# The order and the queues of the first loads: x, wqkv and the identity

**Profiler page.** How to read it: one execution, slowest core, us unless ns; L and a number is a source line. 1 busy time by engine, 2 the same in 40 slices (tenths; PEclk the granted TensorE clock), 3 DMA queues, 4 the chain that set the end, 5 groups by cost and what they waited for, 6 DMA issues and landing times.

```text
span 120.0 us, 2155 instructions; the slowest of 8 cores (117.7 to 120.0 us)
## 1 busy us (share of the span) xinstructions
PE 103.7 (86%) x834; PEld 87.4 (73%) x834; DVE 78.9 (66%) x178; ACT 57.4 (48%) x125; POOL 55.8 (47%) x50
## 2 busy tenths in 40 slices
PE   1900599999997999879999999999499999999990
PEld 1200298699542756469999999999399978899990
DVE  0037957496999977996638663579999766843311
ACT  4002588999991446577330323265930736223200
POOL 6000891195391999979796400522686900000000
PEclk9995557999999999999999999999958999999999
DMA  2999999960000030000000010000000000000011
GB/s 49 224 270 326 338 223 294 318 248 5 3 0 0 0 87 5 0 0 0 5 0 0 0 44 5 0 0 0 0 5 3 3 0 5 0 0 0 0 44 44
DMA packets 2762, 7.65 MB, mean 64 GB/s; under 512 B 448, under 2 KB 1088, under 8 KB 2496
## 3 DMA queue, kind: packets, MB, share of 16 engines
q1 hardware_dynamic: 2464, 6.73, 19.0%
q10 hardware_dynamic: 288, 0.79, 2.7%
HBM read 7.12 MB, written 0.26 MB: 62 GB/s over the span
## 4 chain that ended last, share of the span: by engine, by line
PE 73%; DVE 16%; DMA 7%; issue 2%; ACT 1%; SPq 0%; DVEq 0%
PE bank L1068 10%; PE bank L1070 10%; PE bank L1069 9%; DMA xin<-x 7%; PE bank L1413 6%; PE bank L1226 5%; PE bank L1083 3%; PE bank L1179 3%; PE bank L1077 3%; PE bank L1108 3%; DVE v_pad L303 2%; DVE rs_t L711 2%; PE bank L1124 2%; PE bank L1244 2%; PE bank L1103 2%; PE bank L1300 2%
## 5 line engine op out<-in xcount | busy, mean ns | idle before, releaser
L1068 PE MATMUL bank<-dn_hi,h_hi 128*128 128x256 f32 x40 | 11.5, 288 | 1.8 <-DVE h_lows L343 1.8
L1226 PE MATMUL bank<-q_heads,kT 128*128 128x512 f32 x24 | 12.1, 605 | 0.8 <-DVE attending L276 0.8
L1077 PE MATMUL bank<-cst,xn 128*128 128x128 f32 x22 | 5.0, 341 | 7.7 <-DVE xn L730 7.6
L1070 PE MATMUL bank<-dn_lo,h_hi 128*128 128x256 f32 x40 | 11.4, 284 | 0.0
L1069 PE MATMUL bank<-dn_hi,h_lows 128*128 128x256 f32 x40 | 11.3, 282 | 0.0
L631 ACT ACTIVATE h_hi<-bank 128x512 fp32r<-128x512 f32 x10 | 6.0, 599 | 10.9 <-PE bank L1070 9.0
L343 DVE SCALAR_TENSOR_TENSOR h_lows<-bank,h_hi 128x512 fp32r<-128x512 f32 x10 | 6.8, 687 | 6.7 <-ACT h_hi L631 6.7
L1077 PEld LDWEIGHTS bank<-cst,xn 128*128 128x128 f32 x22 | 2.8, 164 | 10.8 <-issue 6.9
L1068 PE MATMUL bank<-xT_hi,up_hi 128*128 128x256 f32 (+1 forms) x36 | 10.1, 281 | 0.0
L1069 PE MATMUL bank<-xT_hi,up_lo 128*128 128x256 f32 (+1 forms) x36 | 10.0, 279 | 0.0
L1070 PE MATMUL bank<-xT_lo,up_hi 128*128 128x256 f32 (+1 forms) x36 | 10.0, 278 | 0.0
(11 more groups left out here) (206 smaller groups left out, 329.0 us busy)
## 6 DMA issues: line engine op xcount, KB each, us to landing
up_f<-up_q SPq DMA_DIRECT2D x1, 1024.0 KB, 12.4
dn_f<-dn_q SPq DMA_DIRECT2D x1, 1024.0 KB, 16.9
wb_f<-wb SPq DMA_DIRECT2D x1, 896.0 KB, 9.9
wb_f<-wqkv ACTq DMA_DIRECT2D x2, 384.0 KB, 7.8
attending<-lora SPq DMA_DIRECT2D x1, 768.0 KB, 10.6
row<-rows SPq DMA_DIRECT2D x1, 576.0 KB, 14.1
xin<-x SPq DMA_DIRECT2D x2, 256.0 KB, 7.2
cst<-table SPq DMA_DIRECT2D x1, 372.5 KB, 9.3
```

Of the source, the lines that this page charges most:

```text
L1068: pe.matmul(ps, a_hi, b_hi, start=start, stop=False)
L1070: return pe.matmul(ps, a_hi, b_lo, start=False, stop=stop)
L1077: ins = pe.transpose(features(ps)[:, kt, j * P:(j + 1) * P], xn[:, t, kt * P:(kt + 1) * P], ident)
L1226: pe.matmul(S[i % 2][:, :], slot_keys(kT[:, g, :], sl), q_heads[:, g, h0:h0 + nh, QSLICE[sl]], start=True, stop=True).then_inc(s["scores_r ...
```

**Starting point.**

| what | value |
|---|---|
| time, median of 3 runs | 121.34 us (121.16 to 121.9) |
| time of the profiled execution | 121.8 us |
| span of the profiled execution, slowest core | 120.0 us (cores: 117.7 to 120.0) |
| TensorE busy | 103.7 us (86%) |
| VectorE busy | 78.9 us (66%) |
| ScalarE busy | 57.4 us (48%) |
| GpSimd busy | 55.8 us (47%) |
| chain that ended last, by engine | TensorE 73%, VectorE 16%, DMA 7%, ScalarE 1% |
| DMA wait on that chain | the load of x, 7% |
| granted TensorE clock of the slowest core, mean | 0.943 |

**Computes.**

```python
x = x + attn_a(layernorm(x), Wqkv, bqkv, Wout, bout, slopes)   # decaying linear attention, 16 heads of 16
x = x + ffn(layernorm(x), ...)                                 # 4-bit weights, scales per 64, LoRA of rank 16, relu
x = x + attn_b(layernorm(x), Wq, bq, ..., rand_matrix)         # rotary, sin/cos features of q and k
x = x + ffn(layernorm(x), ...)                                 # the same weights again
# x: (4, 512, 256) float32; Wqkv: (256, 768); hidden size of the ffn 1024
def layernorm(x, eps=1e-5):
    m, v = mean(x, -1), var(x, -1)
    return (x - m) / sqrt(v + eps)
# attn_a begins with  qkv = layernorm(x) @ Wqkv + bqkv
```

**Modification.** Both halves of wqkv are issued by SyncE, directly behind the two halves of x and ahead of the other constants and weights. The identity, which SyncE issued third, is now ScalarE's only transfer. A helper of ScalarE that loads a function table gets another name, since its old one hid the input `table`; its calls are the same. Nothing that is computed, and no wait, changes.

```diff
         def _(sp):
             sp.dma_start(xin[:, 0:2, :], x[:, 0:2, :]).then_inc(s["x_in0"], 16)
             sp.dma_start(xin[:, 2:4, :], x[:, 2:4, :]).then_inc(s["x_in1"], 16)
-            sp.dma_start(cst[:, C_IDENT:C_DELTA], table[:, C_IDENT:C_DELTA]).then_inc(s["ident_in"], 16)
+            sp.dma_start(qkv_f[:, 0, :], wqkv[:, 0, :]).then_inc(s["qkv_in0"], 16)
+            sp.dma_start(qkv_f[:, 1, :], wqkv[:, 1, :]).then_inc(s["qkv_in1"], 16)
             sp.dma_start(cst[:, C_DELTA:C_ALL], table[:, C_DELTA:C_ALL]).then_inc(s["table_in"], 16)
             sp.dma_start(lora_f, lora).then_inc(s["lora_in"], 16)
             sp.dma_start(vec[:], cols).then_inc(s["vec_in"], 16)
...
-            def table(nth, function):
+            def load_table(nth, function):
 
                 act.activation(table_test[:, nth:nth + 1], eps[:], function)
 
-            act.dma_start(qkv_f[:, 0, :], wqkv[:, 0, :]).then_inc(s["qkv_in0"], 16)
-            act.dma_start(qkv_f[:, 1, :], wqkv[:, 1, :]).then_inc(s["qkv_in1"], 16)
+            act.dma_start(cst[:, C_IDENT:C_DELTA], table[:, C_IDENT:C_DELTA]).then_inc(s["ident_in"], 16)
             act.wait_ge(s["eps_set"], 1)
-            table(0, ACT.Sqrt)
+            load_table(0, ACT.Sqrt)
```

More of the change, by code:

```diff
@@ L539, in _ @@
             act.activation(lora_r, lora_f, ACT.Copy).then_inc(s["lora_hi"], 1)
-            table(1, ACT.Exp)
+            load_table(1, ACT.Exp)
             act.wait_ge(s["vec_in"], 16)
@@ L608, in _ @@
             move_scores(9)
-            table(2, ACT.Sqrt)
+            load_table(2, ACT.Sqrt)
             deviations(2, 0, 2)
@@ L654, in _ @@
             act.activation(rs_y[:, 0:48], rs_t[:, 0:48], ACT.Sqrt).then_inc(s["norm_root"], 1)
-            table(3, ACT.Sin)
+            load_table(3, ACT.Sin)
             def sines(i):
```

**Effect.** Faster: a run takes 2.5% less time than it did.

The changed kernel took 118.28 us in the median of four runs (118.24 to 118.71), and the kernel before, in runs beside it, 121.43 us (121.16 to 121.9): a ratio of 0.9753 with a 95% interval of 0.9719 to 0.9787, 3.15 us less. The profiled execution took 118.24 us. Its slowest core spans 116.4 us, where the kernel before has 120.0, and its cores lie between 115.5 and 116.4 us, where they lay between 117.7 and 120.0.

The account below looks back on a forecast made before the run. The prediction took the arrival of x to bound the kernel at the change. From 121.34 us it took 2.2 for x's earlier arrival and added 0.1 for LoRA: 119.2 us, range 117.7 to 120.8 us.

Parts of the forecast that it names:

- x is the last transfer waited for on the chain, and all that it gains lies on the path: VectorE takes up the second half of x at 9.65 us, the chain's last transfer wait; all 2.0 to 2.3 us count.
- While x moves, about as much of wqkv moves as of x, 512 KB, which costs 2.0 to 2.3 us: Two queues on 16 transfer engines: removing 512 KB of wqkv ahead of x's completion, at 224 to 268 GB/s, saves 2.0 to 2.3 us.
- x complete at about 7.4 us: Load of x: its second half, taken up at 9.65 us before, would be complete at about 7.4 us.
- The two halves of wqkv land at about 8.5 and 10 us, near when ScalarE wants them: Load of wqkv behind x: lands at about 8.5 and 10 us; ScalarE wants it at 9.2 and 10.0 us.
- LoRA, at about 14 us, takes away a tenth or two: LoRA transfer: lands at about 14 us, read at about 13.9 us instead of 16.0; costs at most a tenth or two.
- The stretch in which TensorE begins its dense work at half clock moves and isn't shortened: Start of TensorE's dense work, at half clock: counted as moved, not shortened.
- The strongest argument for a slower kernel: a single queue starts slower than two, and wqkv lands near 14 us: Second half of wqkv late, ScalarE moves transposed x 1.7 us later: 123.0 us; chance of slower by over 1%: 0.05.

**Why the kernel is faster, and where the prediction fell short.**

The main cause is that x no longer moves beside wqkv. In the means of the eight cores VectorE took up the second half of x at 8.52 us before and at 5.37 us after, 3.15 us earlier; the last row of x had ended 3.33 us earlier, the first projection matmul came 3.31 us earlier, the first one of the next projection (q) 3.37, and the time fell by 3.15 us, from 121.43 to 118.28. With one half of wqkv put back on ScalarE's queue beside x, x was 1.57 us later and the time 1.56 us longer (119.84 us; by the ratios to the kernel before, 1.4), with no other wait on a transfer ahead of the projections. With LoRA's 768 KB beside x instead, and wqkv behind it, x came at 8.04 us and the time was 120.93 us: what delays x is data beside it, not wqkv as such.

It needed a second thing, which the change brings too: wqkv comes directly behind x, ahead of everything else. With only the identity moved, ahead of wqkv on ScalarE's queue, x was complete 1.7 us earlier than before (6.82 us), but ScalarE waited until 11.97 us for the second half of wqkv, and the kernel took 120.90 us against 121.50.

The points of the prediction:

- *x is the last transfer waited for on the chain, and all that it gains lies on the path.* Right: x came 3.15 us earlier in the mean and the time fell by 3.15 us. That the two are equal to the digit is luck: the mean of the eight spans fell by 2.84 us.
- *While x moves, about as much of wqkv moves as of x, 512 KB, which costs 2.0 to 2.3 us.* This is the step that failed, in its size. The transfer engines take turns by rows, not by bytes: with wqkv on its queue cut into rows of 1.5 KB instead of 3 KB, in the kernel before and with nothing else changed, the second half of x came at 7.36 us instead of 8.52. The trace records each row's packet: when the 64th, 96th and 128th row of x had ended, 39, 70 and 104 rows of wqkv had ended in the kernel before, in the mean of the cores, and 41, 73 and 106 with the rows cut in half; when the last of x's 256 rows had, 244 rows of wqkv, 732 KB, had ended and not 512 KB. x has 256 rows of 2 KB, and wqkv 256 rows of 3 KB. Row for row that is 768 KB beside x before, against the identity's 64 KB after, which the sum left at nothing: 704 KB less, and 721,000 bytes at the 224 to 268 GB/s of the profile take 2.7 to 3.2 us, an estimate. Measured: 3.15 us by VectorE's taking up x, 3.33 by the last row of x. The term was 2.2 us and should have been about 3, and the predicted time, 119.2 us, would have been 118.4.
- *x complete at about 7.4 us.* It was 5.53 us on the slowest core. That core's own gain, 4.1 us from 9.65, compares two executions with different slowest cores; the cores of the kernel before lay between 7.35 and 9.65 us, and those of the changed one between 4.80 and 5.77.
- *The two halves of wqkv land at about 8.5 and 10 us, near when ScalarE wants them.* Nearly right: on the slowest core the first half was there by 7.45 us and the second at 8.98, where ScalarE had waited 0.71 us for it. In the mean the second half is rounded from 9.00 us, and when the same kernel was run again from 9.61. x and wqkv now end close together: the chain that ended last goes through x's load in the first profile (4% of the span) and through wqkv's in the second (7%). So x still earlier would bring little; no run moves it far enough to show that.
- *LoRA, at about 14 us, takes away a tenth or two.* It landed earlier, at 12.99 us on the slowest core, but ScalarE now waits for it on all eight cores (0.75 to 2.23 us), where in the kernel before it waited on none. From the first q matmul to the end the cores of the kernel before took 100.0 to 100.2 us; in the changed one they took 100.1 to 101.2, some 0.6 more in the mean. The two cores with 101.2 are those with the earliest q matmuls, and on both of them, and on no other, TensorE waits 0.5 us for LoRA's low part (who waited for whom on one of the two: us in all, times, longest):

```profile
ACT h_lows L539 <- DMA attending<-lora: 1.6, 1, 1.6
...
PE bank L1155 <- DVE h_lows L781: 0.5, 1, 0.5
```

  The slowest core took 100.1 us, so the time of this execution hardly shows it. The rest of the 0.6 us was not followed.
- *The stretch in which TensorE begins its dense work at half clock moves and isn't shortened.* Right for the work: from the first projection matmul to the first of q it took 4.72 us before and 4.66 after, in the means. The low clock itself didn't move as a whole. On the slowest core it began between 9 and 12 us in both kernels, and was over some 3 us earlier in the changed one, which has 0.79 between 15 and 18 us where the kernel before has 0.50 (windows: first two rows before, last two after; the granted clock is the third figure from the right):

```profile
9.00:12.00 3.00, 0.23 (x1) 0.26 (x2) 2.24 (x12) 0.64 (x2) 0.00 (x0) 0.51 1.05 328
15.00:18.00 3.00, 3.00 (x15) 3.00 (x15) 1.51 (x3) 2.45 (x3) 3.00 (x4) 0.50 0.99 220
...
9.00:12.00 3.00, 1.85 (x8) 1.46 (x9) 2.34 (x4) 1.75 (x3) 2.85 (x5) 0.57 0.99 286
15.00:18.00 3.00, 3.00 (x12) 2.35 (x12) 1.46 (x2) 2.99 (x10) 0.00 (x0) 0.79 0.99 223
```

- *The strongest argument for a slower kernel: a single queue starts slower than two, and wqkv lands near 14 us.* It didn't come about: between 3 and 6 us the engines moved 233 GB/s, 224 before, and wqkv was there by 9.00 us in the mean.

The Trainium skill's page "DMA: Bandwidth & Descriptors", in the section "Queues, rings and completion order", says that each transfer engine goes round the queues that have work for it, a packet at a time, and that a packet is typically 9 to 17 descriptors. The traces agree on the turns and differ on their length. The turns are of one row here, whatever its length. In the kernel before, between the 32nd and the 112th row of x, the eight cores have the ends of 632 rows of x. A row of wqkv starts 1 to 4 ns before such an end 795 times, where any other distance as wide has some 150; another row of x does so 182 times, where any other distance has some 140. So after a row of x an engine nearly always took a row of wqkv. And with 128 rows of 3 KB beside its second half x came 1.45 to 1.57 us later, with 128 rows of 6 KB 2.67.

**What to carry to other kernels.**

Two queues filled at the start share the same engines, and each row of the one waits for about one row of the other, so what is wanted first stands alone at the head, or beside shorter rows (wqkv in rows half as long brought x 1.16 us earlier, though wqkv came later for it and the time was 121.26 us). Before you price such a move, compare row lengths, not sizes. Then ask what is waited for next: here x 1.7 us earlier with wqkv late gave 0.6 us, and x 3.15 us earlier with wqkv directly behind it 3.15.

**What the runs showed of the hardware that was not expected.**

A transfer's share of the engines goes with the length of its rows. In the kernel before, with wqkv in rows of 3 KB, no core waited for it, and its last row had ended at 8.64 us in the mean. In rows of 1.5 KB, with the same queue, order and bytes, beside the table, LoRA (rows of 6 KB) and the ffn's weights (8 KB), its last row ended at 11.64 us, and every core waited for its second half, 1.5 to 2.8 us, until 12.25 us in the mean.

A small transfer ahead on the other queue shields the first transfer beside it: with the identity's 64 KB in rows of 512 bytes ahead of wqkv or LoRA, at most one row of theirs had ended on any core when the first half of x had, and it came at 4.0 to 4.1 us, as with nothing but the identity beside it (4.19), and at 5.83 us with wqkv there from the start.
